# Gated attention and FFN on eight cores: order of the split work in the prologue, and dummy matmuls between its transposes and its first value products

## What was changed

On ScalarE the high halves of weight rows 1 to 3 move from ahead of token tile 0 (row 3: from behind it) to behind token tile 1. On TensorE fourteen more dummy matmuls stand between the transposes of token tile 1 and value tile 0. On VectorE the remainders of token tiles 0 and 1 stand ahead of those of weight rows 1 to 3, and tokens 2 and 3 are normalised ahead of the remainder of value tile 0.

```diff
--- before.py
+++ after.py
@@ -103,6 +103,7 @@
 WO_AT = 53
 TAIL_WEIGHTS = [1.0, 1.0]
 WARM_UP = 11
+BRIDGE = 14
 
 
 def gated_attention_ffn(nc, x, wqkv, colb_t, bv, wo, bo, gu_packed, gu_scales, dn_packed, dn_scales,
@@ -788,6 +789,9 @@
                 nc.tensor.matmul(longs[:, 0:512], pt_sb[:, 0, 0, 0:P], pt_sb[:, 0, 0, :], start=True, stop=True)
             pe.wait_ge(ident_in, 16)
             for kind, i in PROLOGUE:
+                if (kind, i) == ("v", 0):
+                    for _ in range(BRIDGE):
+                        nc.tensor.matmul(longs[:, 0:512], pt_sb[:, 0, 0, 0:P], pt_sb[:, 0, 0, :], start=True, stop=True)
                 if kind == "x":
                     pe.wait_ge(xn_done[i], 1)
                     fill_transposes(unit[kind, i], lambda k: x_buf[:, i, k * P:(k + 1) * P], KT)
@@ -930,8 +934,7 @@
 
             act.wait_ge(const_done, 1)
             nc.scalar.activation(mn[:, 0:1], neghalf[:, 0:1], ACT.Exp).then_inc(table_loaded, 1)
-            for k in range(KT - 1):
-                w_to_hi("v", k)
+            w_to_hi("v", 0)
             for kind, i in PROLOGUE:
                 if kind == "x":
                     unit_to_hi(unit[kind, i], xT[:, 0, :, i * P:(i + 1) * P], KT * P, KT)
@@ -939,8 +942,9 @@
                     dec_to_hi(i)
                 else:
                     first_read(kind, i)
-                if (kind, i) == ("x", 0):
-                    w_to_hi("v", KT - 1)
+                if (kind, i) == ("x", 1):
+                    for k in range(1, KT):
+                        w_to_hi("v", k)
                 if (kind, i) == ("x", 3):
                     w_to_hi(0, 0)
                     w_to_hi(0, 1)
@@ -1130,15 +1134,15 @@
             normalise(0)
             normalise(1)
             w_to_lo("v", 0)
+            prologue_lo("x", 0)
+            prologue_lo("x", 1)
             w_to_lo("v", 1)
-            prologue_lo("x", 0)
             w_to_lo("v", 2)
             w_to_lo("v", 3)
-            prologue_lo("x", 1)
             token_stats(2)
-            prologue_lo("v", 0)
             normalise(2)
             normalise(3)
+            prologue_lo("v", 0)
             prologue_lo("x", 2)
             prologue_lo("x", 3)
             token_stats(3)
```

## The program it belongs to

```python
x  = L0_attn_x                                  # [4, 1024, 512] f32
xn = layernorm(x)
q, k, v = split(xn @ Wqkv + bqkv)               # 16 heads of 32
p  = softmax(q k^T / sqrt(32) + alibi_causal_bias)
s  = (p v) @ Wo + bo
gate, up = split(xn @ dequant_fp4(gate_up).T)   # 2 x 1408
y  = (silu(gate) * up) @ dequant_fp4(down).T
g  = silu(y / rms(y))
return x + s * g
```

## Baseline

| | |
|---|---|
| time, median of 3 runs (lowest to highest) | 261.91 us (260.82 to 300.58) |
| profiled execution: its time, its span on the slowest core (core 3) | 260.92 us, 259.1 us |
| spans of the eight cores | 257.5 to 259.1 us |
| busy share of TensorE, VectorE, ScalarE, GpSimd | 94%, 76%, 68%, 48% |
| granted TensorE clock in slices of 6.5 us | 9, 7, 7, then 9 throughout |
| chain that ended last | TensorE 82%, ScalarE 5%, issue 4%, VectorE 3%, DMA 3% |

### Its profile

The page is one execution under the profiler, slowest core; times in us unless marked ns, Lnnn a source line. Parts: engine busy times, 40 slices in busy tenths (PEclk is TensorE's granted clock), DMA queues, the critical chain, the costliest instruction groups (busy, mean ns, idle before and its releaser), DMA issues.

```text
span 259.1 us, 5454 instructions; the slowest of 8 cores (257.5 to 259.1 us)
## 1 busy us (share of the span) xinstructions
PE 244.0 (94%) x1931; PEld 144.9 (56%) x1931; DVE 196.2 (76%) x430; ACT 175.1 (68%) x314; POOL 123.5 (48%) x141
## 2 busy tenths in 40 slices
PE   8498989999897999999999999999999999999993
PEld 3143544466564666656666666565666656666541
DVE  4558896677799998777878779897879668777244
ACT  3414457568978798866887887968686668678220
POOL 2013978806757366723145864656141140305782
PEclk9779999999999999999999999999999999999999
DMA  7899101220202020232011020202042110400004
GB/s 189 246 292 298 38 0 51 71 58 6 61 3 62 3 61 4 68 102 52 19 45 42 21 60 5 63 6 58 10 136 100 44 51 13 162 3 1 3 1 162
DMA packets 14763, 17.28 MB, mean 67 GB/s; under 512 B 3088, under 2 KB 9360, under 8 KB 14608
## 3 DMA queue, kind: packets, MB, share of 16 engines
q1 hardware_dynamic: 14736, 16.93, 22.7%
HBM read 9.58 MB, written 1.05 MB: 41 GB/s over the span
## 4 chain that ended last, share of the span: by engine, by line
PE 82%; ACT 5%; issue 4%; DVE 3%; DMA 3%; POOL 1%; SPq 1%; ACTq 0%; DVEq 0%; POOLq 0%
PE work L655 47%; PE pt L647 14%; PE ops L760 7%; PE longs L740 4%; PE pt L676 3%; DMA h_region<-in_wqkv 3%; PE work L693 2%; PE longs L774 2%; PE shorts L740 2%; ACT pt_sb L844 1%; PE work L774 1%; PE shorts L774 1%; POOL wgu_sb L532 1%; ACT wqkv_sb L837 1%; DVE pt_sb L1008 1%
## 5 line engine op out<-in xcount | busy, mean ns | idle before, releaser
L1008 DVE SCALAR_TENSOR_TENSOR pt_sb<-pt,pt_sb 128x512 f16<-128x512 f32 (+1 forms) x96 | 54.9, 598 | 26.9 <-ACT pt_sb L844 26.6
L655 PE MATMUL work<-xT,wgu_sb 128*128 128x512 f16 x264 | 64.5, 379 | 0.3 <-POOL wgu_sb L532 0.3
L844 ACT ACTIVATE pt_sb<-pt 128x512 f16<-128x512 f32 (+1 forms) x96 | 46.5, 517 | 13.5 <-PE pt L647 13.4
L868 ACT ACTIVATE scores_sb<-scores_sb,mn 128x256 f32<-128x256 f32 (+1 forms) x64 | 52.8, 825 | 2.5 <-DVE mn L1062 2.4
L647 PE MATMUL pt<-ident,scores_sb 128*128 128x128 f32 x320 | 46.1, 274 | 0.7 <-ACT x_region L881 0.4
L647 PEld LDWEIGHTS pt<-ident,scores_sb 128*128 128x128 f32 x320 | 37.3, 141 | 12.5 <-issue 3.3
L551 POOL TENSOR_TENSOR x_region<-ident,scales_in 128x512 f16<-128x512 f16 (+2 forms) x36 | 34.5, 969 | 20.4 <-DVE code_bits L1039 14.2
L655 PEld LDWEIGHTS work<-xT,wgu_sb 128*128 128x128 f16 x264 | 23.6, 98 | 21.7 <-issue 0.8
L655 PE MATMUL work<-xT,wqkv_sb 128*128 128x512 f16 x144 | 35.1, 379 | 0.6 <-issue 0.6
L1062 DVE CUSTOM_DVE_ANT_0 scores_sb<-longs,dist 128x1024 f32<-128x1024 f32 (+1 forms) x32 | 34.6, 1082 | 0.0
L655 PE MATMUL work<-wqkv_sb,h_region 128*128 128x512 f16 x132 | 31.4, 379 | 0.0
(11 more groups left out here) (86 smaller groups left out, 335.7 us busy)
## 6 DMA issues: line engine op xcount, KB each, us to landing
k<-qk_nat SPq DMA_DIRECT2D x64, 64.0 KB, 2.0
h_region<-in_wqkv SPq DMA_DIRECT2D x12, 256.0 KB, 7.1
q<-qk_nat SPq DMA_DIRECT2D x64, 32.0 KB, 1.9
x_region<-in_x SPq DMA_DIRECT2D x3, 512.0 KB, 9.5
x_region<-in_wo SPq DMA_DIRECT2D x1, 1024.0 KB, 5.5
x_region<-in_x SPq DMA_DIRECT2D x1, 1024.0 KB, 5.0
out<-x_region SPq DMA_DIRECT2D x4, 256.0 KB, 2.2
code_region<-in_gu_packed SPq DMA_DIRECT2D x1, 704.0 KB, 9.1
```

What stands on the lines that cost most here:

```text
L655: mm = nc.tensor.matmul(dst, *terms[i], start=(i == 0), stop=(i == n - 1))
L844: nc.scalar.activation(dst, src, ACT.Copy, scale=scale).then_inc(unit_hi, 1)
L868: nc.scalar.activation(scores_of[n], scores_of[n], ACT.Exp, bias=mn[:, s % 4:s % 4 + 1], scale=-1.0).then_inc(exp_done, 1)
L1008: nc.vector.scalar_tensor_tensor(out=dst, in0=src, scalar=scale, in1=hi, op0=ALU.mult, op1=ALU.subtract).then_inc(unit_lo, 1)
```

## Forecast, written ahead of the run

TensorE was taken to set nearly the whole end, at its lower clock where the change acts. Bridging the gap gains 2.4 us on one core, counted as 1.0 to 1.5 for late cores: 260.3 us, range 258.6 to 262.2.

## Timing with the edit

Run time went down by 0.92%.

| | before | after |
|---|---|---|
| time, median | 261.75 us | 259.23 us |
| time of the profiled execution, its span | 260.92, 259.1 us | 259.79, 258.0 us (core 4) |
| spans of the eight cores | 257.5 to 259.1 us | 256.1 to 258.0 us |

The ratio of after to before is 0.9908, interval 0.9897 to 0.992: 0.92% of 261.75, 2.4 us. Both medians are of 12 runs; the three of before that stand ahead are among its 12. Executions in which cores ran well over 10 us longer at a lower clock (280.74 us was one of the change's) are left out of all ratios and counts. The two profiled executions lie only 1.1 us apart, because before's was nearly as short as its shortest and the change's is one of its longer ones.

The account below looks back on a forecast made before the run.

Parts of the forecast that it names:

- the dummies take 3.1 us and fit the gap: TensorE before value tile 0: fourteen dummies, some 0.22 us each without queueing, take 3.1 us, from 7.6 to 10.7.
- value tile 0 ends near 14.0 instead of 16.44, and the 2.4 us pass on: TensorE: three products precede weight row 3 (usable at 11.9), nine after take 2.0 us; 2.4 us reach value tile 2.
- that moving the value remainder helps the gain to pass on: VectorE: the 0.69 us value remainder at 17.11 no longer delays normalising tokens 2 and 3, so 2.4 us should pass.
- the discount for cores with late tokens: Cores like core 6: dummies start near 9 us, end near 13, gain nothing; 1.0 to 1.5 of 2.4 us counted.
- The stated way to lose: Slowest core's dummies at the lower clock: 6.2 us, value tile 0 starts at 13.8, costing some 2 us, about 263.8.

## Afterwards

### Why the prediction was right, and which of its terms was mis-sized

The prediction gave 260.3 us with 258.6 to 262.2; measured were 259.23 us, a gain of 2.4 where it counted on 1.0 to 1.5. Its sum was also a little off: 261.91 less 1.0 to 1.5 is 260.4 to 260.9, so 260.3 stood for 1.6.

**The main cause: the clock.** TensorE ran the first value tile at the lower of its two clocks, 1.2 GHz, because it had stood idle from 7.6 to 11.14 us, and the fourteen dummies keep it at 2.4 GHz. The granted clock on core 3, one of the two that ended last, was 0.50 from 9.8 to 15.8 us; with the change it is 1.00 on that core throughout, and the twelve products take 2.75 instead of 5.30 us. With the dummies alone, nothing reordered, the kernel took 0.9922 of the time before, 2.0 of the 2.4 us. With the reordering alone it took 0.9975. The Trainium skill, page "TensorE: Matmul & The Clock Gate", Part 1, puts it so: "the default state is throttled, and activity releases the throttle"; it gives 426.7 and 215.7 ns from start to start of 512-column matmuls at the two levels. The traces agree: 0.43 us between the weight loads of dummies that run at the lower level, and 2.60 / 12 = 0.217 us for the second value tile at the higher.

**Right: the dummies take 3.1 us and fit the gap.** They took 3.02 us on a core with early tokens and end about when the rows of weights are there. They cost nothing there, because nine of twelve products wait for row 3, which becomes usable between 11.3 and 12.4 us on the eight cores before, and between 11.3 and 12.3 with the change.

**Right: value tile 0 ends near 14.0 instead of 16.44, and the 2.4 us pass on.** On core 3 it ended at 11.16 + 2.75 = 13.91, value tile 2 started at 18.50 instead of 21.07, and the 238 us from there to the end are the same before and after.

**Wrong, without weight: that moving the value remainder helps the gain to pass on.** With the remainder of value tile 0 put back ahead of normalising tokens 2 and 3, and all else as in the change, the time was 0.9911 of before. VectorE waits 0.81 us for the scale of tokens 2 and 3 anyway, and they are ready (16.18 us on core 3) before TensorE is done with value tile 1 (16.34). The 2.4 us passed on because TensorE goes straight from value tile 1 to these transposes.

**Mis-sized: the discount for cores with late tokens.** The prediction took core 6, whose transposes still ran after 7.6 us, said that such a core gains nothing, and cut 2.4 to 1.0 to 1.5 us. The mechanism is there: on core 4 after, the dummies started at 9.06, the first of them ran 0.43 us apart, and products could start only at 12.93. But two things were misjudged. Lateness belongs to an execution and not to a core: core 6 was late before and early after (dummies from 7.60 us), and a second profile of the same changed kernel had no late core (spans 256.0 to 257.2 us). It is also not in every execution. Of the eleven of the change, seven have no core above 257.5 us and took 258.7 to 259.3 us, a gain of 2.4 to 3.1; the other four have one core each at 257.9 to 258.6 us and took 259.7 to 260.4, a gain of 1.4 to 2.0, near the discounted one. The median falls among the seven. (One of the four was traced; that late tokens are the cause in the other three is likely, but not shown.) And a late core gains a little too: value tile 2 began at 20.10 on the late core 4 after, against 20.37 on the late core 6 before. The late core costs 258.0 instead of some 256.7 us of span in an execution that has one.

**The stated way to lose** was dummies at the lower clock on the slowest core throughout, 6.2 us. No trace has it; the longest took 3.87 us with the change and 4.04 with the dummies alone, since the clock rose during them.

What the reordering adds beside the dummies is small and hardly reaches the time. With the dummies alone value tile 2 began at 19.3 us on the median core, with the whole change at 18.6, but on the cores whose tokens came late at 20.07 and 20.38 with the dummies alone and at 20.10 with the change, and the intervals of the two times (0.9901 to 0.9943, 0.9895 to 0.9927) overlap. What stays open is why the tokens land late on some cores in some executions.

### What to carry to other kernels

When TensorE idles a few microseconds between a warm-up and its first real work, price the work behind the gap at the granted clock of its own stretch: bridging a 3.5 us gap halved a 5.3 us stage here. Size the bridge by the last late operand and not by the mean, since seven dummies held the clock on six of eight cores, the other two ended at 258.7 and 258.9 us, and the kernel took 0.9963 of before. Only seven and fourteen were run; a longer bridge also holds back a core whose tokens come late, so its length is a choice between the two. A late start on one core in one trace is a draw of that execution: count over several executions how often some core has it before taking it off the gain.

### What the runs showed that was not expected

The profile's granted clock can read 1.00 while TensorE still runs at the lower level. On core 4 after, every window from 6 to 14 us reads 1.00, yet the weight loads of the dummies (start, duration) stand 0.43 us apart until 10.34:

```profile
9.48 0.15 PEld L794 LDWEIGHTS longs<-pt_sb 128*128 128x128 f16 x1 [0.28 <-issue]
9.91 0.15 PEld L794 LDWEIGHTS longs<-pt_sb 128*128 128x128 f16 x1 [0.28 <-issue]
10.34 2.10 PEld L794 LDWEIGHTS longs<-pt_sb 128*128 128x128 f16 x10 [0.28 <-issue]
```

From there ten stand in 2.10 us. The same holds for the eleven warm-up dummies, which take 4.87 us at that spacing on core 3 before and on core 4 after, with a granted clock of 1.00. On most cores the transposes behind the warm-up ran at the higher clock; on core 4 it rose only at 10.34 us, more than 4 us after the warm-up had ended. With the dummies alone core 1 shows the same 2.01 us for its transposes and the same spacing of the dummies, until 10.87 us, beside a granted clock of 0.50 to 0.55; there the warm-up took 3.94 us, so the clock had risen once and fallen again. So early in these traces the spacing of the matmuls tells the clock, and a granted clock of 1.00 does not.

Nor was it expected that the clock would hold or fall on nearly the same activity. In the kernel with seven dummies core 6 shows

```profile
9.00:10.00 1.00, 0.70 (x4) 0.10 (x1) 0.33 (x1) 0.17 (x1) 0.00 (x0) 1.00 0.92 221
10.00:11.00 1.00, 0.39 (x1) 0.10 (x1) 0.51 (x1) 0.49 (x2) 0.00 (x0) 1.00 0.90 279
11.00:12.00 1.00, 0.35 (x1) 0.10 (x1) 0.55 (x2) 0.96 (x2) 0.00 (x0) 1.00 0.96 321
```

and it stayed at 1.00, with its nine products in 2.12 us. Core 4, busy for 0.64, 0.34 and 0.39 us of the same three microseconds, fell to 0.65 in the next one. Why one fell and the other did not is open.
